# A transformer layer with 4-bit attention weights: one turn for K and Q, one load for K and V, output heads on VectorE

## What was changed

K and Q lie side by side in `acc`, `swapped` and `roped`, and each of the three rotary steps becomes one operation over both (1024 columns), with a table of the same width (`rope`, 1 MB, in place of 640 KB); the two swaps of halves become one pair of instructions over both. The codes of K and V lie side by side, are loaded in one transfer and converted in one operation on GpSimd. All 32 output heads are added by VectorE into one accumulator; ScalarE's scaling, GpSimd's adds and the sum of the two accumulators go. In the second norm the centring and the products with `ln_w` go by blocks of 128. All high parts of the weights are made on ScalarE and all low parts on VectorE (before, five high parts were VectorE's and four low parts GpSimd's). The order lists of all engines are written anew.

```diff
-K_AT, Q_AT, V_AT, O_AT = 0, KV_COLS, KV_COLS + Q_COLS, 2 * KV_COLS + Q_COLS
+K_AT, V_AT, Q_AT, O_AT = 0, KV_COLS, 2 * KV_COLS, 2 * KV_COLS + Q_COLS
+BLOCKS = {"KV": (K_AT, Q_AT), "Q": (Q_AT, O_AT), "O": (O_AT, CODES)}
-ACT_OUT = {3, 7, 11, 15, 19, 23, 27}
...
 POOL_STEPS = """
-... normed.3@7 add_out.3@5 add_out.3@6 split_lo.1 split_lo.2 split_lo.4 split_lo.8"""
+norm_x.2 convert.KV@0 convert.Q@0 convert.KV@1 convert.Q@1 set_mask add_pairs@0 cosine@0 sine@0 rope_sum@0 ...
+normed.3@5 add_pairs@7 cosine@7 normed.0@6 normed.1@6 sine@7 rope_sum@7 normed.2@6 normed.3@6 normed.0@7
+normed.2@7 normed.1@7 normed.3@7"""
...
 ACT_STEPS = """
-... split_hi.1 z.hi y.keep table.Sqrt y.root table.Silu silu.0 split_hi.4 silu.1 ...
+... split_hi.0 split_hi.2 table.Sqrt z_hi.0 z_hi.1 y.keep z_hi.2 z_hi.3 y.root table.Silu split_hi.3 silu.0 ...
...
 DVE_STEPS = """
-... y.sum add_out.0@7 add_out.1@7 add_out.2@7 add_out.3@7 y.center z y.stats y.var split_hi.3 y.rstd ...
+... add_out.3@7 split_lo.0 center.0 center.1 z_lo.0 z_lo.1 center.2 y.stats y.var center.3 z_lo.2 y.rstd z_lo.3 ...
...
+        def cosine(eng, ops, g):
+            eng.wait_ge(rope_in, 16)
+            wait_summed(eng, g, K)
+            wait_summed(eng, g, Q)
             after(eng, s_done, TT * (g - 1))
+            ops.tensor_tensor(roped[:, g % 2], acc[:, K:Q + 1], rope[:, 0], ALU.mult).then_inc(cos_set, 1)
+
+        def sine(eng, ops, g):
+            eng.wait_ge(rope_in, 16)
+            eng.wait_ge(swap_done, g + 1)
+            ops.tensor_tensor(swapped[:], swapped[:], rope[:, 1], ALU.mult).then_inc(sin_set, 1)
+
+        def rope_sum(eng, ops, g):
+            eng.wait_ge(cos_set, g + 1)
+            eng.wait_ge(sin_set, g + 1)
+            ops.tensor_tensor(roped[:, g % 2], roped[:, g % 2], swapped[:], ALU.add).then_inc(rope_set, 1)
...
-            def swap(g, w):
-                wait_summed(act, g, w)
-                after(act, rope_set[w], g)
-                nc.scalar.activation(swapped[0:HALF, w], acc[HALF:HD, w], ACT.Copy)
-                nc.scalar.activation(swapped[HALF:HD, w], acc[0:HALF, w], ACT.Copy).then_inc(swap_done[w], 1)
+            def swap(g):
+                wait_summed(act, g, K)
+                wait_summed(act, g, Q)
+                after(act, rope_set, g)
+                nc.scalar.activation(swapped[0:HALF], acc[HALF:HD, K:Q + 1], ACT.Copy)
+                nc.scalar.activation(swapped[HALF:HD], acc[0:HALF, K:Q + 1], ACT.Copy).then_inc(swap_done, 1)
...
-            def scale_out(g, n):
...
             def add_out(g, n):
                 nn = HPG * g + n
+                dve.wait_ge(out_done, nn + 1)
                 for nb in range(NB):
+                    dve.wait_ge(y_added if nn else own_in, NB * (nn - 1) + nb + 1 if nn else 16)
+                    nc.vector.scalar_tensor_tensor(out=yt[:, nb], in0=out_bank(nn)[:, nb * OWN:(nb + 1) * OWN],
+                                                   scalar=o_sc[:, nb, nn:nn + 1], in1=yt[:, nb], op0=ALU.mult,
                                                    op1=ALU.add).then_inc(y_added, 1)
...
+                if name == "center":
+                    kb = int(at)
+                    dve.wait_ge(y_mean, 1)
+                    nc.vector.tensor_tensor(z[:, kb], yt[:, kb], mean_bank[:, 0:OWN], ALU.subtract).then_inc(z_set, 1)
+                if name == "z_lo":
+                    kb = int(at)
+                    dve.wait_ge(nxt_set, kb + 1)
+                    nc.vector.scalar_tensor_tensor(out=nxt_lo[:, kb], in0=z[:, kb], scalar=ln_w[:, kb:kb + 1],
+                                                   in1=nxt_hi[:, kb], op0=ALU.mult,
+                                                   op1=ALU.subtract).then_inc(nxt_lo_set, 1)
...
             def scores(g, n):
                 if n == 0:
-                    pe.wait_ge(rope_set[K], g + 1)
-                    pe.wait_ge(rope_set[Q], g + 1)
+                    pe.wait_ge(rope_set, g + 1)
```

More of the change, by code:

```diff
@@ L78 @@
[L78 to L82, removed]
@@ L94 @@
[L94 to L98, removed]
@@ L99 @@
[L99 to L103, removed]
@@ L126 @@
[L126 to L130, removed]
@@ L131 @@
-PE_STEPS = """
[L132 to L136, removed]
@@ L137 @@
-project.V1@2 scores.0@1 scores.1@1 project.V2@2 project.V3@2 turn.3@0 scores.2@1 project.K0@3 project.K1@3
-scores.3@1 project.K2@3 values.1@0 turn.0@1 project.K3@3 project.Q0@3 turn.1@1 project.Q1@3 project.Q2@3 turn.2@1
-project.Q3@3 out.0@0 project.V0@3 turn_v@2 project.V1@3 project.V2@3 turn.3@1 out.1@0 scores.0@2 scores.1@2
-project.V3@3 values.1@1 out.2@0 project.K0@4 scores.2@2 project.K1@4 out.3@0 project.K2@4 scores.3@2 project.K3@4
-project.Q0@4 turn.0@2 out.0@1 project.Q1@4 turn.1@2 project.Q2@4 turn.2@2 project.Q3@4 scores.0@3 scores.1@3
@@ L142 @@
-project.V0@4 turn.3@2 scores.2@3 turn_v@3 project.V1@4 project.V2@4 out.1@1 values.1@2 project.V3@4 out.2@1
-scores.3@3 project.K0@5 turn.0@3 project.K1@5 out.3@1 project.K2@5 turn.1@3 project.K3@5 project.Q0@5 scores.0@4
-out.0@2 project.Q1@5 turn.2@3 project.Q2@5 scores.1@4 out.1@2 scores.2@4 turn.3@3 project.Q3@5 out.2@2
-project.V0@5 turn_v@4 project.V1@5 project.V2@5 values.1@3 project.V3@5 project.K0@6 out.3@2 turn.0@4 project.K1@6
-project.K2@6 scores.3@4 project.K3@6 project.Q0@6 turn.1@4 turn.2@4 out.0@3 scores.0@5 scores.1@5 project.Q1@6
@@ L147 @@
-project.Q2@6 turn.3@4 out.1@3 project.Q3@6 project.V0@6 turn_v@5 scores.2@5 out.2@3 project.V1@6 project.V2@6
-values.1@4 project.V3@6 project.K0@7 turn.0@5 out.3@3 project.K1@7 scores.3@5 turn.1@5 project.K2@7 project.K3@7
-project.Q0@7 out.0@4 scores.0@6 project.Q1@7 turn.2@5 project.Q2@7 scores.1@6 out.1@4 turn.3@5 project.Q3@7
-scores.2@6 out.2@4 values.1@5 out.3@4 turn_v@6 scores.3@6 turn.0@6 project.V0@7 out.0@5 turn.1@6 project.V1@7
-project.V2@7 out.1@5 project.V3@7 scores.0@7 scores.1@7 turn.2@6 turn.3@6 scores.2@7 out.2@5 values.1@6 out.3@5
@@ L152 @@
-turn.0@7 scores.3@7 turn_v@7 out.0@6 turn.1@7 turn.2@7 out.1@6 out.2@6 turn.3@7 out.3@6 values.0@7 values.1@7
-out.0@7 out.1@7 out.2@7 out.3@7 y.mean y.turn unit.0 unit.1 unit.2 turn_h.0 unit.3 unit.4 unit.5 turn_h.1 unit.6
-unit.7 turn_h.2 unit.8 unit.9 turn_h.3 unit.10 unit.11"""
+load_x.0 load_x.1 load_scales load_x.2 load_x.3 load.KV@0 load.Q@0 load.KV@1 load.Q@1 load_rope load.KV@2
+load_mask load.Q@2 load.KV@3 load.Q@3 load.O@1 load.O@0 load_own load.KV@4 load.KV@5 load.Q@4 load.Q@5 load.KV@6
@@ new lines @@
+normed.2@7 normed.1@7 normed.3@7"""
+ACT_STEPS = """
+root.0 root.1 root.2 xt_hi.0 xt_hi.1 root.3 xt_hi.2 xt_hi.3 scaled.K0@0 scaled.Q0@0 scaled.Q2@0 scaled.V0@0 swap@0
+copy_v@0 scaled.K0@1 table.Exp scaled.Q0@1 scaled.Q2@1 scaled.V0@1 exp.0@0 exp.1@0 swap@1 scaled.K0@2 exp.2@0
+copy_pt.0@0 scaled.Q0@2 copy_pt.1@0 copy_pt.2@0 scaled.Q2@2 exp.3@0 scaled.V0@2 exp.0@1 swap@2 copy_pt.3@0
+scaled.K0@3 convert.O@0 exp.1@1 out_hi.1@0 exp.2@1 scaled.Q0@3 copy_v@1 copy_pt.0@1 scaled.Q2@3 copy_pt.1@1
+exp.3@1 copy_pt.2@1 scaled.V0@3 exp.0@2 swap@3 copy_pt.3@1 scaled.K0@4 exp.1@2 exp.2@2 convert.O@1 copy_v@2
@@ new lines @@
+out_hi.1@1 scaled.Q0@4 copy_pt.0@2 exp.3@2 scaled.Q2@4 copy_pt.1@2 copy_pt.2@2 scaled.V0@4 swap@4 scaled.K0@5
+exp.0@3 copy_pt.3@2 exp.1@3 convert.O@2 out_hi.1@2 exp.2@3 scaled.Q0@5 copy_v@3 exp.3@3 copy_pt.0@3 copy_pt.1@3
+scaled.Q2@5 exp.0@4 copy_pt.2@3 copy_pt.3@3 scaled.V0@5 exp.1@4 convert.O@3 scaled.K0@6 swap@5 exp.2@4 exp.3@4
+out_hi.1@3 copy_v@4 scaled.Q0@6 copy_pt.0@4 copy_pt.1@4 scaled.Q2@6 copy_pt.2@4 scaled.V0@6 copy_pt.3@4 exp.0@5
+swap@6 exp.1@5 scaled.K0@7 exp.2@5 convert.O@4 exp.3@5 copy_v@5 copy_pt.0@5 out_hi.1@4 scaled.Q0@7 copy_pt.1@5
@@ new lines @@
+copy_pt.2@5 scaled.Q2@7 convert.O@5 scaled.V0@7 exp.0@6 copy_pt.3@5 exp.1@6 swap@7 exp.2@6 copy_v@6 out_hi.1@5
+convert.O@6 copy_pt.0@6 copy_pt.1@6 exp.3@6 split_hi.1 exp.0@7 copy_pt.2@6 copy_pt.3@6 exp.1@7 convert.O@7
+out_hi.1@6 exp.2@7 copy_v@7 copy_pt.0@7 exp.3@7 copy_pt.1@7 copy_pt.2@7 copy_pt.3@7 out_hi.0@7 out_hi.1@7
+split_hi.0 split_hi.2 table.Sqrt z_hi.0 z_hi.1 y.keep z_hi.2 z_hi.3 y.root table.Silu split_hi.3 silu.0 split_hi.4
+split_hi.5 silu.1 split_hi.6 silu.2 h_hi.0 h_hi.1 split_hi.7 split_hi.8 split_hi.9 h_hi.2 silu.3 split_hi.10
@@ new lines @@
+center.3 z_lo.2 y.rstd z_lo.3 split_lo.2 split_lo.3 gated.0 split_lo.4 split_lo.5 gated.1 split_lo.6 h_lo.0
+gated.2 split_lo.7 h_lo.1 split_lo.8 split_lo.9 h_lo.2 gated.3 split_lo.10 h_lo.3 split_lo.11 result"""
+PE_STEPS = """
+turn_x.0 turn_x.1 turn_x.2 begin.0 turn_x.3 begin.1 begin.2 begin.3 project.Q0@0 project.Q1@0 project.Q2@0
+project.Q3@0 project.V0@0 project.V1@0 project.V2@0 project.V3@0 turn_v@0 project.K0@1 project.K1@1 project.K2@1
+project.K3@1 project.Q0@1 project.Q1@1 project.Q2@1 scores.0@0 scores.1@0 project.Q3@1 project.V0@1 project.V1@1
@@ new lines @@
+project.V2@1 scores.2@0 project.V3@1 turn.0@0 project.K0@2 scores.3@0 project.K1@2 project.K2@2 project.K3@2
```

(77 more changed lines are left out.)

245 lines of the change are left out of this document (84 added, 161 removed).

## The program it belongs to

```python
def reference(...):
    x = x + attn(layernorm(x))        # x: 2 x 512 x 512
    x = x + ffn(layernorm(x))

def attn(h):                          # 32 heads, 8 K/V heads, head size 128
    q, k, v = (h @ dequant(c, s) for c, s in ((q_codes, q_scales), (k_codes, k_scales), (v_codes, v_scales)))
    # dequant: (codes - 8) * scales, one scale for 128 rows of a column
    q, k = rope(q), rope(k)
    p = softmax(q @ k.T / sqrt(128) + causal)
    return (p @ v) @ dequant(o_codes, o_scales)

def ffn(h):                           # 512 -> 1792 -> 512
    nx = h * rsqrt(mean(h * h) + eps) * ln_w
    return (silu(nx @ gate_w.T) * (nx @ up_w.T)) @ down_w.T
```

## The kernel as it stood

| | |
|---|---|
| time, median of 3 runs | 199.26 us (198.76 to 200.22) |
| the profiled execution: its own time, and its span on the slowest core | 198.76 us, 197.0 us |
| busy: TensorE / VectorE / ScalarE / GpSimd | 158.1 / 146.2 / 139.6 / 133.8 us |
| share of DMA queue time, read from HBM | 54.8%, 34.18 MB |

### Its profile

The page is one execution under the profiler, slowest core; times in us unless marked ns, Lnnn a source line. Parts: engine busy times, 40 slices in busy tenths (PEclk is TensorE's granted clock), DMA queues, the critical chain, the costliest instruction groups (busy, mean ns, idle before and its releaser), DMA issues.

```text
span 197.0 us, 3630 instructions; the slowest of 8 cores (194.7 to 197.0 us)
## 1 busy us (share of the span) xinstructions
PE 158.1 (80%) x1090; PEld 110.8 (56%) x1090; DVE 146.2 (74%) x383; ACT 139.6 (71%) x306; POOL 133.8 (68%) x123
## 2 busy tenths in 40 slices
PE   0178497979989979989989979898583499869993
PEld 0157225445566565567557657566463378658872
DVE  0777575877578868888789799598938648998971
ACT  3143776999989979999999999999661545541610
POOL 1044779999999999999999999954728900803000
PEclk9999969999999999999999999999888769999999
DMA  5999184999397863999920620899497000000001
GB/s 148 230 294 352 61 178 151 246 324 331 125 334 201 291 231 108 349 270 324 291 105 0 223 100 3 329 299 312 116 384 269 0 3 0 0 0 0 3 0 53
DMA packets 7363, 34.67 MB, mean 176 GB/s; under 512 B 816, under 2 KB 1200, under 8 KB 4400
## 3 DMA queue, kind: packets, MB, share of 16 engines
q1 hardware_dynamic: 7344, 34.44, 54.8%
HBM read 34.18 MB, written 0.26 MB: 175 GB/s over the span
## 4 chain that ended last, share of the span: by engine, by line
PE 37%; ACT 18%; issue 15%; POOL 13%; DVE 11%; DMA 4%; SPq 1%; DVEq 0%; ACTq 0%; POOLq 0%
PE bank L942 6%; PE bank L1032 5%; PE bank L1034 5%; PE bank L1033 4%; DMA up<-x 4%; DVE acc L735 4%; POOL probs L462 4%; ACT probs L609 3%; PE bank L938 3%; PE bank L988 3%; PE bank L951 2%; POOL roped L446 2%; POOL codes L419 2%; ACT part L593 2%; ACT pt L616 2%
## 5 line engine op out<-in xcount | busy, mean ns | idle before, releaser
L770 DVE SCALAR_TENSOR_TENSOR yt<-bank,scales_sb,yt 128x128 f32<-128x128 f32 x100 | 27.7, 344 | 1.8 <-PE bank L1008 1.6
L942 PE MATMUL bank<-xt_hi,codes 128*128 128x512 f16 x60 | 23.8, 397 | 4.2 <-ACT codes L417 2.4
L735 DVE SCALAR_TENSOR_TENSOR acc<-bank,scales_sb,acc 128x512 f32<-128x512 f32 x32 | 23.9, 748 | 3.2 <-PE bank L942 1.6
L942 PE MATMUL bank<-xt_lo,codes 128*128 128x512 f16 x60 | 23.7, 395 | 0.0
L720 DVE SCALAR_TENSOR_TENSOR pair<-bank,scales_sb,part 128x128 f32<-128x128 f32 x64 | 18.1, 344 | 7.3 <-PE bank L938 4.4
L951 PE MATMUL bank<-roped 128*128 128x128 f32 (+3 forms) x64 | 22.4, 444 | 1.3 <-issue 1.3
L462 POOL TENSOR_SCALAR probs<-probs,recips 128x128 f32<-128x128 f32 (+3 forms) x32 | 18.9, 595 | 6.4 <-DVE recips L752 6.0
L419 POOL TENSOR_SCALAR codes<-codes_in 128x512 f16<-128x512 int32 (+1 forms) x16 | 20.1, 1259 | 2.4 <-DMA codes_in<-qkv_codes 1.2
L593 ACT ACTIVATE part<-bank,scales_sb 128x128 f32<-128x128 f32 x64 | 18.4, 378 | 4.2 <-PE bank L938 4.1
L938 PE MATMUL bank<-xt_hi,codes 128*128 128x128 f16 x128 | 17.6, 220 | 4.2 <-DVE acc L735 2.7
L452 POOL TENSOR_TENSOR roped<-roped,swapped 128x512 f32<-128x512 f32 x16 | 20.2, 1271 | 0.7
(11 more groups left out here) (118 smaller groups left out, 429.5 us busy)
## 6 DMA issues: line engine op xcount, KB each, us to landing
codes_in<-qkv_codes SPq DMA_DIRECT2D x8, 1024.0 KB, 9.6
codes_in<-o_codes SPq DMA_DIRECT2D x8, 1024.0 KB, 7.7
codes_in<-qkv_codes SPq DMA_DIRECT2D x16, 256.0 KB, 7.0
codes_in<-down_w SPq DMA_DIRECT2D x1, 3584.0 KB, 12.7
gate<-gate_w SPq DMA_DIRECT2D x3, 1024.0 KB, 8.8
up<-up_w SPq DMA_DIRECT2D x3, 1024.0 KB, 13.9
up<-x SPq DMA_DIRECT2D x4, 256.0 KB, 5.1
rope_k_sb<-rope_k SPq DMA_DIRECT2D x1, 512.0 KB, 10.8
```

Of the source, the lines that this page charges most:

```text
L735: last = nc.vector.scalar_tensor_tensor(out=dst, in0=src[:], scalar=by, in1=so_far, op0=ALU.mult, op1=ALU.add)
L770: nc.vector.scalar_tensor_tensor(out=dst, in0=src, scalar=by, in1=dst, op0=ALU.mult, op1=ALU.add).then_inc(y_added, 1)
L942: last = nc.tensor.matmul(dst[:], wk[:, kb], xx[:, kb], start=xx is xt_hi, stop=xx is xt_lo)
```

## On the chip

New time over old: 0.9619, so faster.

The changed kernel takes 192.36 us (median of 4 runs, 190.55 to 192.55) against 199.41 us before (4 runs): a ratio of 0.9619, 95% interval 0.9536 to 0.9702, or 7.0 us less. One of the four runs, at 192.25 us, was a slow one, with one die longer at a lower clock, and the ratio leaves it out.

What follows compares the result with a forecast made beforehand. The prediction took ScalarE and GpSimd to set the attention stage's pace, TensorE and VectorE close behind, with the second norm also on the path. Gains of 2 (attention), 2 (norm) and 0.5 us (feed-forward) took 199.3 to 194.8 us, range 190.5 to 200.0.

Steps and rivals of the forecast that it cites:

- What bounds the attention stage: Attention stage: ScalarE and GpSimd set the pace at 19.52 of 20 us; the change levels four engines at 17.5 to 18.5.
- The additions for VectorE: Attention stage: seven more heads of four blocks for VectorE, about 28 x 0.28 us = 7.8 us in a stream.
- Two microseconds in the attention stage: Attention stage: pace improves 3 to 5% at most; with waits among engines in fixed orders, 2 us of 100 gained.
- Two microseconds in the norm: Second norm: without the 4.51 us GpSimd subtraction beside VectorE's low parts, and with centring by blocks, about 2 us gained.
- Zero to 1 us in the feed-forward part: Weight splits move to ScalarE and VectorE; VectorE loses casts, gets four more subtractions: zero to 1 us gained.
- The risk named: Attention stage: VectorE, 7.8 us heavier, becomes what everything waits for; with K's wait, 202 us; chance of slower 0.15.
- The other half of that risk: Merged rotary turn: K's scores wait for Q's sum, losing 1 us per group, 202 us; chance of slower 0.15.
- The sum: Whole kernel: gains of 2 + 2 + 0.5 us, 4.5 us off 199.3, giving 194.8 us.

## Looking back

### Why the prediction was right, and where its sizes were not

The main cause of the 7.0 us lies after the last scores, where 8 of the 9 us of the median core were gained: operations of VectorE and GpSimd on SBUF data no longer hold each other up there. GpSimd has no weight subtractions any more, and none of VectorE's stands beside the last softmax scaling. With only four weight subtractions put back on GpSimd the changed kernel took 195.56 us in place of 192.36, its norm 2.9 us and its feed-forward part 2.3 us longer. With the norm and feed-forward part of the change alone on the old kernel the time fell from 199.3 to 194.0 us. The attention part alone, with the weights loaded in the old order, brought 1.2 us (197.9 against 199.1 in the same rounds).

**What bounds the attention stage: right in the main.** The prediction held that ScalarE and GpSimd set the pace (19.5 of 20 us busy each) and that the four engines would come out nearly level, at 17.5 to 18.5. They came out at 19.1 (TensorE), 18.3 (VectorE), 18.4 (ScalarE) and 16.9 (GpSimd), so TensorE lies above that band and GpSimd below it. The additions for VectorE were forecast at 7.8 us and took 7.7, each 344 ns as before, and the stage still became shorter.

**Two microseconds in the attention stage: 1.1 to the last scores, and 2.4 more in its close.** The prediction did not look at the close, the 15 us from the last scores to the last head. It took 14.9 us before and 12.5 after. In the kernel before, the last softmax scaling on GpSimd took 2.65 us beside a VectorE subtraction and 0.69 in the changed one; with the attention part alone, where that pair stood as before, the close took 14.4 us. So some 1.9 us are this pair and 0.5 the rest, GpSimd's adds and the joining of two accumulators, which went. To the last scores two larger effects were hidden in the 1.1 us. With seven heads put back on ScalarE and GpSimd that stretch took 4.0 us more than in the changed kernel and the kernel 196.47 us, so moving the heads is worth more than the forecast 2 us; and it took 2.9 us more than in the kernel before, so something else in the attention part costs time. Which step that is stays open.

**Two microseconds in the norm: right in size and in cause.** The norm fell from 5.75 to 3.35 us. The prediction blamed the GpSimd subtraction beside VectorE's low parts and also credited the centring by blocks; with GpSimd's subtractions back and the blocks kept, the norm took 6.25 us, as VectorE's subtraction ahead of the centring was drawn out from 2.29 to 5.21 us. So the quiet of GpSimd is what counts. From the start of the low parts to the gate product it is 2.5 us before and 0.5 after; of the other 0.4 us the blocks can be the cause, an estimate from the centring, 0.69 us for 512 columns and 0.28 for a block. The blocks alone were not tried.

**Zero to 1 us in the feed-forward part: the term that was mis-sized.** It measured 3.1 us. The prediction weighed VectorE's work, which hardly changed (28.7 us busy in this part before, 27.1 after, on core 0), and missed two effects. The first is waiting. On core 0, TensorE's waits for low parts of weights fell from 2.9 to 0.9 us, among them the one behind VectorE's cast of 5.00 us, which takes 1.23 us with GpSimd at rest:

```profile
PE bank L1032 <- DVE w_lo_late L478: 1.5, 1, 1.5
...
PE bank L1032 <- POOL w_lo_early L478: 0.9, 1, 0.9
PE bank L1032 <- DVE w_lo_early L478: 0.5, 1, 0.5
```

in the kernel before (waits on core 0 during the feed-forward part: total, times, longest), and in the changed one

```profile
PE bank L970 <- DVE nxt_lo L829: 0.9, 2, 0.5
PE bank L970 <- DVE w_lo_early L462: 0.9, 2, 0.7
```

where the first line is the norm's output: one of its two waits, 0.44 us, ends with the start of the gate product, the other, 0.47 us, is new within it.

The second is TensorE's clock. In the first 4 us of the gate product it was granted at 0.62 before and at 1.00 after, on core 0. By those rows the clock cost the kernel before 4 x 0.38 = 1.5 us, as an estimate. The one core of the changed kernel that had the low clock there shows the same price:

```profile
149.90:153.90 4.00, 3.97 (x9) 3.14 (x10) 3.60 (x11) 2.65 (x6) 0.00 (x0) 0.50 0.01 4
```

This is core 6 (the clock is the third number from the end). It did 9 products where core 0 did 14, and its feed-forward part took 37.8 us against 36.3. Fewer waits (2.0 us), the new one (0.5) and the clock (1.5) add up to 3.0 of the 3.1 us. Why the clock was high on seven cores is not shown: the norm of core 6 was as short as theirs, 3.3 us.

**The risk named** was that VectorE, 7.8 us heavier, would become the engine that all wait for, at 202 us. It did not: with seven heads taken off VectorE again the stretch to the last scores took 4.0 us more. The other half of that risk, K waiting for Q in the merged turn, did not show either: with both turned apart in the same places, that stretch took 1.85 us more, and the time was the same (191.45 us).

**The sum** of 4.5 us was right in direction, and 194.8 us lay 2.4 above the measured time. On the median core 9.05 us were gained, twice the sum; the time shows 7.0, since in the profiled execution two of the eight cores had a clock of 0.81 in most of the feed-forward part and spent 39 us on it in place of 36.3. That the time came nearer to the forecast than the cores did is this clock's doing and luck for the sum.

### What to carry to other kernels

When an operation of VectorE or GpSimd on SBUF data takes much longer than its like (2.3 to 6 times here), look for the other engine's operation whose end it follows, and price both as one after the other: work given to an idle GpSimd isn't free when VectorE reads SBUF beside it. If such a pair can't be avoided, move it to where nobody waits for it: moved from the last softmax to an earlier one, it left the close of this kernel 1.9 us shorter. In a stage where several engines stand at 17 to 19.5 of 20 us, take work from the two fullest, and look at the close of the stage apart, where one stretched operation can be worth more than the whole stage before it. When cores begin at different times, compare lengths within a core: they repeat within a few tenths of a microsecond where the starts differ by 3 us. When both halves of a change are tried apart, the order of the loads must go with the half that needs it, or a wait for data hides the answer.

### What the runs showed of the hardware

- Some operations of VectorE and GpSimd on SBUF data exclude each other for their whole length, in both directions: a GpSimd scaling of 0.69 us took 2.65 and ended 0.56 us behind VectorE's subtraction of two SBUF tensors; a VectorE cast of 1.23 us took 5.00 and ended 1.08 us behind GpSimd's subtraction, and a VectorE subtraction of 2.29 us took 5.21 and ended 2.15 us behind GpSimd's. The second to start carries the wait in its own recorded length, not as idle time. The Trainium skill, page "SBUF — State Buffer", section "SBUF: two separate sides", calls the ports that the two share "an exclusive lock, not a bandwidth split"; the traces agree.
- VectorE's additions, which read one operand from PSUM, were not disturbed: all 128 took 333 to 353 ns, most of them beside a GpSimd that was busy for 17 of 20 us. The Trainium skill names there VectorE operations with two SBUF inputs, or in a two-port mode, as those that need the lock; the traces agree for the additions and the subtractions, and no run shows in which mode the cast ran.
- A GpSimd float32 product of two tensors takes 1.27 us for 512 columns and 2.36 for 1024: by these two rows 2.1 ns a column and 0.18 us for each operation, so merging two saves 0.18 us of GpSimd's time.
- Two of eight cores were granted 0.81 of the clock through most of the feed-forward part, although their work was the same: 41 products in 10 us, where another core made 48. They were neighbours, cores 2 and 3. In five of 13 runs of the kernel before a pair of neighbours also stood lowest, at a mean of 0.925 to 0.939: cores 0 and 1 twice, 2 and 3 twice, 6 and 7 once.
- The low clock in the first 4 us of the gate product cost a core 1.5 us: 37.8 us for the feed-forward part at 0.50 there, 36.3 at 1.00, in the same execution.
